# Context matmuls issued two contexts at a time, at every second step of the tensor engine

### What is the reference?

```python
def attention(xn):                      # rotary q and k; 16 heads, 4 kv heads
    scores = einsum('bthd,bshd->btsh', q, k) / sqrt(8)
    probs = softmax(scores, axis=2)     # over s, 512 keys
    context = einsum('btsh,bshd->bthd', probs, v).reshape(b, t, 128)
    return context @ Wo.T + bo

def ffn(xn):
    gate, up = fp4_linear(xn, w_gate), fp4_linear(xn, w_up)
    return fp4_linear(silu(gate) * up, w_down)

xn = layernorm(x)
out = x + attention(xn) + ffn(xn)
```

### Which lines change?

PE's steps alternate between two orders. At the first of two steps, both contexts stand together in the middle, 16 matmuls in a row; the second step has none. The scores are now issued one for one with the transposed scores, without the lag of one. ScalarE takes a unit ahead of the exponentials at three slots of four and makes the tanh of a gate after them; VectorE takes its units ahead of the maximum at one odd slot and behind it at the next.

```diff
-ORDER = (("T", 0), ("s", -1), ("T", 1), ("u", 0), ("c", 0), ("u", 1),
-         ("T", 2), ("s", 0), ("T", 3), ("s", 1), ("s", 2))
-LAST_ORDER = (("T", 0), ("T", 1), ("T", 2), ("T", 3), ("u", 0), ("c", 0), ("u", 1))
+ORDER = ((("T", 0), ("s", 0), ("T", 1), ("s", 1), ("u", 0), ("c", 0), ("c", 1), ("u", 1),
+          ("T", 2), ("s", 2), ("T", 3), ("s", 3)),
+         (("u", 0), ("T", 0), ("s", 0), ("T", 1), ("s", 1), ("u", 1),
+          ("T", 2), ("s", 2), ("T", 3), ("s", 3)))
+LAST_ORDER = ((("T", 0), ("T", 1), ("T", 2), ("T", 3), ("u", 0), ("c", 0), ("c", 1), ("u", 1)),
+              (("T", 0), ("T", 1), ("T", 2), ("T", 3), ("u", 0), ("u", 1)))
...
-                    for what, k in ORDER if "B" in st else LAST_ORDER:
+                    for what, k in (ORDER if "B" in st else LAST_ORDER)[n // 2 % 2]:
...
-                        if what == "s" and "B" in st and 2 * n + k >= 0:
+                        if what == "s" and "B" in st:
                             scores(i + 1, 1 - par, 2 * n + k)
                         if what == "c" and "O" in st and n == 0:
-                            context(i - 1, 1 - par, SLOTS // 2 - 1)
+                            context(i - 1, 1 - par, SLOTS // 2 - 2 + k)
                         if what == "c" and "C" in st and n:
-                            context(i, par, n // 2 - 1)
+                            context(i, par, n // 2 - 2 + k)
...
-                if "B" in st:
-                    scores(i + 1, 1 - par, TILES - 1)
-
...
-                    if "C" in st and (n % 2 == 0 or "B" not in st):
+                    first = n % 4 == 0 or "B" not in st
+                    if "C" in st and first:
                         exponential(i, 2 * n)
                         exponential(i, 2 * n + 1)
                     if n in us and us[n][0] in ("mT", "xnT", "xqT", "gate", "up", "hT", "outT"):
                         take(us[n])
-                        if us[n][0] == "gate":
-                            squash(us[n])
-                    if "C" in st and "B" in st and n % 2:
+                    if "C" in st and not first:
                         exponential(i, 2 * n)
                         exponential(i, 2 * n + 1)
+                    if n in us and us[n][0] == "gate":
+                        squash(us[n])
...
-                    if n % 2 and n in us and us[n][0] != "gate":
+                    if n % 4 == 3 and n in us and us[n][0] != "gate":
                         take(us[n])
                     if "B" in st and n % 2:
                         maximum(i + 1, n - 1)
                     if n % 2 and n - 1 in us and us[n - 1][0] == "gate":
                         take(us[n - 1])
+                    if n % 4 == 1 and n in us and us[n][0] != "gate":
+                        take(us[n])
```

### Where does the old version spend its time?

How to read it: one execution, slowest core, us unless ns; L and a number is a source line. 1 busy time by engine, 2 the same in 40 slices (tenths; PEclk the granted TensorE clock), 3 DMA queues, 4 the chain that set the end, 5 groups by cost and what they waited for, 6 DMA issues and landing times.

```text
span 1110.8 us, 22029 instructions
## 1 busy us (share of the span) xinstructions
PE 1025.9 (92%) x5161; PEld 364.9 (33%) x5161; DVE 873.1 (79%) x1193; ACT 704.5 (63%) x1384; POOL 680.6 (61%) x928
## 2 busy tenths in 40 slices
PE   2389999999999989999899999999899999999996
PEld 1023333333333333333233333333233333333332
DVE  6697998887979869797688978798697978988530
ACT  0006676766767656676666757676576767677693
POOL 5453758576575827757385775848467585846272
PEclk8568999999999989999899999999899999999998
DMA  6110111111011110101111010111101111110000
GB/s 228 57 43 34 43 46 38 50 30 64 19 56 41 43 47 26 58 28 51 44 32 63 24 58 30 46 51 37 52 21 52 39 47 52 39 48 12 12 13 31
DMA packets 33100, 50.12 MB, mean 45 GB/s; under 512 B 10624, under 2 KB 19072, under 8 KB 32960
## 3 DMA queue, kind: packets, MB, share of 16 engines
q1 hardware_dynamic: 32960, 48.61, 13.3%
HBM read 33.66 MB, written 12.58 MB: 42 GB/s over the span
## 4 chain that ended last, share of the span: by engine, by line
PE 57%; POOL 14%; DVE 12%; issue 11%; DMA 2%; POOLq 2%; ACT 2%; SPq 1%; DVEq 1%; ACTq 0%
PE cps L553 15%; PE scT L541 14%; PE sc L528 13%; DVE negm L751 6%; PE misc L518 4%; PE misc L493 4%; POOL qs L902 3%; DVE gt L778 2%; PE misc L501 2%; POOL qp L897 2%; POOL qs L914 2%; POOL xn L931 2%; POOL xn L933 2%; POOLq L303 1%; PE misc L507 1%
## 5 line engine op out<-in xcount | busy, mean ns | idle before, releaser
L751 DVE TENSOR_REDUCE negm<-sc 128x2 f32<-128x1024 f32 x512 | 607.1, 1211 | 125.7 <-PE sc L528 123.5
L654 ACT ACTIVATE probs<-scT 128x512 f32<-128x512 f32 x960 | 521.1, 594 | 241.1 <-PE scT L541 219.8
L528 PE MATMUL sc<-K,Q 72*128 72x512 bf16 x1024 | 357.6, 393 | 33.4 <-DMA K<-k_scr 24.3
L541 PE MATMUL scT<-Q,K 75*128 75x512 bf16 x960 | 370.1, 388 | 14.5 <-issue 12.2
L553 PE MATMUL cps<-probs,V 128*32 128x512 f32 x2048 | 276.4, 612 | 0.5 <-ACT probs L654 0.5
L541 PEld LDWEIGHTS scT<-Q,K 75*128 75x128 bf16 x960 | 94.5, 98 | 269.2 <-ACT probs L654 180.9
L528 PEld LDWEIGHTS sc<-K,Q 72*128 72x128 bf16 x1024 | 99.1, 99 | 153.1 <-DVE negm L751 52.2
L927 POOL TENSOR_TENSOR xn<-xn,xst 128x512 f32<-128x512 f32 x16 | 16.9, 1058 | 125.9 <-DVE xst L825 125.9
L931 POOL TENSOR_TENSOR hh<-hh,hmag 128x704 f32<-128x704 f32 x32 | 54.1, 1692 | 55.6 <-DVE hmag L710 55.4
L553 PEld LDWEIGHTS cps<-probs,V 128*32 128x32 f32 x2048 | 40.5, 108 | 107.0 <-ACT probs L654 93.5
L942 POOL TENSOR_TENSOR hh<-gt,up 128x352 f32<-128x352 f32 x64 | 59.5, 929 | 25.8 <-ACT up L635 23.8
(11 more groups left out here) (113 smaller groups left out, 1123.1 us busy)
## 6 DMA issues: line engine op xcount, KB each, us to landing
Q<-q_scr SPq DMA_DIRECT2D x64, 288.0 KB
q_scr<-qp SPq DMA_DIRECT2D x48, 128.0 KB
K<-k_scr SPq DMA_DIRECT2D x96, 48.0 KB
x_all<-x SPq DMA_DIRECT2D x16, 256.0 KB, 5.2
rep<-d_scr SPq DMA_DIRECT2D x16, 256.0 KB, 3.3
out<-ob SPq DMA_DIRECT2D x16, 256.0 KB, 2.1
k_scr<-kp SPq DMA_DIRECT2D x16, 96.0 KB, 1.8
ksin<-kk SPq DMA_DIRECT2D x16, 64.0 KB, 2.9
```

The source lines that it names most:

```text
L528: nc.tensor.matmul(sc[:, q % NS, :], Q[0:KC, par, h, t * P:t * P + P], K[0:KC, par, h // GH, :], start=True, stop=True).then_inc(s_sc, 1)
L541: nc.tensor.matmul(transposed(b, e), K[0:KM, par, g, c * P:c * P + P], Q[0:KM, par, GH * g + j, :], start=True, stop=True).then_inc(s_scT, 1)
L654: nc.scalar.activation(probs[:, e % NP, :], transposed(b, e), ACT.Exp, scale=SCALE).then_inc(s_exp, 1)
L751: nc.vector.tensor_reduce(negm[:, g, col:col + 2], sc[:, q % NS:q % NS + 2, :], AX.X, ALU.max, negate=True).then_inc(s_max, 1)
```

### What were the times without the change?

| what | value |
|---|---|
| time, median of 3 (lowest to highest) | 1121.18 us (1114.3 to 1123.5) |
| span of the profiled execution | 1110.8 us |
| PE busy | 1025.9 us, 92% |
| VectorE (DVE) busy | 873.1 us, 79% |
| ScalarE (ACT) busy | 704.5 us, 63% |
| GpSimd (POOL) busy | 680.6 us, 61% |
| share of the chain that ended last: PE, POOL, DVE, issue | 57%, 14%, 12%, 11% |

### What was predicted before the run?

PE was taken to set the pace, busy 62.88 of 64 us. Saved turns gave at most about 30 us, but the burst outweighed them, losing 20 to 30 us in all: 1143 us, range 1092 to 1180.

### Did it help?

The kernel now needs 11.0% more time.

The changed kernel takes 1244.16 us (median of six, 1237.08 to 1247.86) against 1119.51 us for the kernel before (six beside it): a ratio of 1.110, interval 1.105 to 1.114. It is 125 us slower, where 1143 us was forecast and 1180 us was the top of the range. The profiled execution took 1237.08 us, with a span of 1235.1 us.

A forecast was written before the change was run, and what follows sets the result against it.

The forecast's parts named there:

- a turn into and out of column tiles: On PE around each context: switching tiling costs about 0.24 us; eight turns fewer per iteration.
- a burst of eight T against two banks of `scT`: Between context pairs, PE outruns ACT's exponentials: two steps take 7.3 to 7.7 us instead of about 7.1.
- the saved turns: On PE, eight turns fewer per iteration: 1.9 us at most of some 64, about 30 us over 16 batches.
- net loss of 20 to 30 us: Whole kernel: 1 to 2 us lost per iteration from the burst between context pairs, 20 to 30 us in all.
- the burst's sum: Between context pairs: exponentials, latency, ACT's copies and tanh make 4.8 to 5.2 us, then a unit 0.59 and contexts 1.9.
- the 0.35 us of latency: Between ACT and PE: added to six exponentials of 0.594 us before the eighth T can start, 3.9 us together.
- the maxima press less: On DVE: four banks hold 2.4 us of its work, as long as a pair of contexts; no loss sized.
- 0.2 to 0.5 us per pair of contexts: At most pairs of contexts: time lost to the burst of T, 1 to 2 us per iteration.

### Why the time went where it did, and which step failed

The main cause is the loss of the scores' lag. Before, the last score of a step was issued behind the first transposed score (T) of the next, and the other three in the second half of their step. In the changed kernel the first scores of a step stand ahead of the pair of contexts, so PE reaches the contexts only when VectorE has taken the maxima that free their banks. With the lag they stand behind the contexts, whose 1.9 us hide VectorE's other work. With pairs of contexts, ScalarE's changed order and the lag kept (VectorE's copies as before the change) the kernel took 1125.8 us; without the lag, and with the copies behind the maxima, it took 1217.9: 92 us. From 200 to 1000 us PE's waits for maxima were 0.5 us in the first and 28.9 in the second, its waits for VectorE's copies 1.2 and 14.0, and the mean granted clock 1.00 and 0.95. With ScalarE's order of before the same step cost 62 us (1146.8 to 1209.2).

In both comparisons the lag and the place of VectorE's copies changed together, so the 92 and the 62 us belong to the two together. The larger waits are those for maxima, and without the lag the copies of q and k did better behind the maxima, by 26 us (1244.2 to 1217.9). Both point to the lag as the larger part. The changed kernel without the lag and with all copies ahead of the maxima, and the lag with all copies behind them, were not run.

The whole loss of 125 us, one part on top of the other: the pairing alone took the kernel from 1119 to 1147 us (28 us lost); ScalarE's changed order with the unit issued first brought it to 1126 (21 gained); dropping the lag and putting the copies behind the maxima, to 1218 (92 lost); copying q and k ahead of a maximum whose scores are already there, to 1244 (26 lost). The parts depend on each other: without the lag ScalarE's changed order gained nothing (1209 with the old order, 1218 with the new).

Point by point:

- That a turn into and out of column tiles costs about 0.24 us, and half of them go, held: a pair of contexts takes 1.86 us where two singles took 2.00, and the unit that no longer has contexts behind it 0.59 where it took 0.68, 0.23 us less a pair.
- That a burst of eight T against two banks of `scT` eats the saved turns held in kind. With pairs, lag and ScalarE's changed order PE waited 22.1 us of 800 for exponentials, never longer than 0.6; eight turns of 0.23 us in each of some 12 iterations are 22 us, and the kernel took 1125.8 us, 7 more than before. So the net loss of 20 to 30 us forecast for the burst was too large for the order on ScalarE that it was made for. The pairing alone, with ScalarE's old order, came to 1146.8 us, near the 1143 forecast for the whole change, but that is in part luck: there T waited only 7.5 us of 800 for exponentials, and units 18.9 for ScalarE's copies. In the burst's sum the 0.35 us of latency was an estimate without a row. In the kernel after, a T that starts at 711.51 has its exponential at 711.94, 0.43 us on, and that part alone is longer.
- The step that failed is the one on VectorE: that the maxima press less, because four banks hold 2.4 us of its work, as long as a pair of contexts (which takes 1.86). It set only the maxima against the banks. But VectorE has long pieces of other work between them (2 us on the hidden scales in one place), and waits of its own for units, and what it holds in the banks depends on where the scores stand to the contexts. PE's waits for maxima went from 0.4 to 40.3 us in 800. With the maxima cut to a quarter the changed kernel took 1122.4 us, in one execution: nearly the whole loss passes through VectorE.
- The parts of the diff that move scores and VectorE's copies were put at nothing, without a reason. They are the 92 and 26 us above. The orders alone, without any pairing, took 1200.0 us, 81 more than before.
- The forecast had no term for the clock, and the clock did not stay at full speed. The changed kernel had a mean granted clock of 0.94 from 200 to 1000 us, the kernel before 0.99. At 551 to 558 us PE waited 0.68 us for a maximum and then 0.93 us for the copy of v, and from 557.8 us the clock stood at 1.2 GHz for 10.3 us; the `scT` and `sc` matmuls there start 0.42 us apart instead of 0.22. One iteration at full clock took 69.5 us, the mean of twelve 73.0, so the clock is some 3.5 of the 8.2 us lost per iteration, by a rough estimate from that one iteration. With short maxima the clock stood at 1.00, so the waits come first.

What stays open: how the 92 us divide between the lag and the copies, and among VectorE's several pieces of other work, wasn't measured, and the forecast of 0.2 to 0.5 us per pair of contexts for the burst was tested only as a sum.

### What carries over to other kernels?

When a long uninterrupted stretch of one engine is made, look at what the engines that share its buffers do at that moment: here the stretch hid their work only where what PE needed back from them was asked for behind it. A lag of one between producer and consumer can look like a detail of the order and be the whole slack. An order of copies on one engine belongs to the order of issue on the other, so change them together: the lag restored alone, with the copies left as changed, took over 1270 us, and with the copies put back as well 1126.

### What did the runs show of the hardware that was not expected?

The clock fell behind waits of less than a microsecond. In the 40 us ahead of the fall at 557.8 us PE was busy for 36.17 of 39.96 us at full clock, and the longest of its waits there, the last, was 0.93 us. Not every such wait went with a fall: the pairing alone had waits of up to 1.2 us and a mean granted clock of 0.99 from 200 to 1000 us. The Trainium skill, "TensorE: Matmul & The Clock Gate", section Part 1: The HAM clock gate, tells of a gate that lets the array run at 1.2 or at 2.4 GHz; the trace agrees, with a mean of 0.52 of full speed from 557.8 to 568.1 us.
